# Quad-wise placing of split queries and keys, and projections moved between the row units, in an attention and routed feed-forward layer

## The diff under test

Pair 0 (heads 0 to 7) is placed one quad at a time: copies of 64 KB for quad 0 of all four units, then those for quad 1. Some of each go through GpSimd's queue, the others through SyncE's. The rows of `qs` and `ks` are ordered dimension first (row = 6 x dimension + term), so a copy writes every sixth row rather than 16 neighbours; the host orders the weight columns to fit. Pair 1's four projections leave the head: two stand among the first scores (before scores 1 and 5), two between row units of quad 1; ScalarE reads their banks twice and GpSimd makes all of their remaining parts. In the head, only three projections precede the first two row units, and the value projections are given out one tile at a time between row units. The loads of x, of the query and of the key weights are split, the mask load shrinks from 512 KB to 64 KB with a GpSimd memset for its zeros, and the loads of the second pair's weights, of `wout`, of `x_rows` and of the feed-forward weights are issued later. The first maxima are sent from ScalarE's queue. The nine products at the very start whose result nobody reads are gone. The first turn of the maxima comes after a different number of units.

```diff
...
-PROJ = [("qk", g) for g in range(4)] + [("v", r) for r in range(VUNITS)] + [("qk", g) for g in range(4, 8)]
+EARLY = 4
+PROJ = [("qk", g) for g in range(EARLY)] + [("v", r) for r in range(VUNITS)]
 PROJ_BANKS = 4
-WARM = 9
+WARM = 0
...
+LATE_PROJECTIONS = [(1, 0, 2), (1, 1, 1)]
+SPARE = 2
+SPARE_AT = {1: EARLY, 5: EARLY + 1}
...
-INTRO = [("qk", 0), ("qk", 1), ("qk", 2), ("qk", 3), ("v", 0), ("v", 1), ("row", 0), ("v", 2), ("row", 1), ("row", 2),
-         ("v", 3), ("row", 3), ("row", 4), ("qk", 4), ("row", 5), ("row", 6), ("qk", 5), ("row", 7), ("row", 8),
-         ("qk", 6), ("row", 9), ("row", 10), ("qk", 7), ("row", 11), ("row", 12), ("sums", 0)]
+INTRO = [("qk", 0), ("qk", 1), ("qk", 2), ("row", 0), ("row", 1), ("qk", 3), ("v", 0), ("row", 2), ("v", 1), ("row", 3),
+         ("v", 2), ("row", 4), ("v", 3), ("row", 5), ("v", 4), ("row", 6), ("v", 5), ("row", 7), ("v", 6), ("row", 8),
+         ("v", 7), ("row", 9), ("row", 10), ("sums", 0), ("row", 11), ("row", 12)]
+TAKEN = [("rest", 0), ("low", 0), ("rest", 1), ("low", 1), ("rest", 2), ("low", 2), ("row", 0), ("row", 1), ("rest", 3),
+         ("row", 2), ("low", 3)] + [("row", k) for k in range(3, 13)]
...
+        def pool_places(g, j, i):
+            part = TERMS[i][QKUNITS[g][2]]
+            if j == 0:
+                last_high = max(n for n, term in enumerate(TERMS) if term[QKUNITS[g][2]] == 0)
+                return part == PARTS - 1 or i == last_high
+            return part > 0
+        def place_early(eng, g, j, i):
+            _, c, which = QKUNITS[g]
             to = ks if which else qs
-            done = pool_placed[c] if pool_places(g, i) else placed[pair][c]
-            eng.dma_start(to[i * HD:(i + 1) * HD, c, pair * PAIR:(pair + 1) * PAIR, :],
-                          parts[:, g % 4, TERMS[i][which], :]).then_inc(done, 16)
+            done = pool_placed[j][c] if pool_places(g, j, i) else placed[j][c]
+            half = P // 2
+            eng.dma_start(to[i:TROWS:len(TERMS), c, j * QUAD:(j + 1) * QUAD, :],
+                          parts[j * half:(j + 1) * half, g, TERMS[i][which], :]).then_inc(done, 16)
+        def place_late(eng, g, i):
+            _, c, which = QKUNITS[g]
+            to = ks if which else qs
+            eng.dma_start(to[i:TROWS:len(TERMS), c, PAIR:HEADS, :],
+                          parts[:, g % 4, TERMS[i][which], :]).then_inc(placed[2][c], 16)
...
-                sp.dma_start(x_t[:, c, :, :], x_t_d[:, c, :, :]).then_inc(x_t_loaded[c], 16)
+                for k in range(KC):
+                    sp.dma_start(x_t[:, c, k, :], x_t_d[:, c, k, :]).then_inc(x_t_loaded[c][k], 16)
             sp.dma_start(wv[:, :, :], wv_d).then_inc(wv_loaded, 16)
-            for kind, i in INTRO:
-                if kind == "qk":
-                    place(i)
-                    if i == 3:
-                        sp.dma_start(x_rows[:, :, :], x_rows_d).then_inc(x_rows_loaded, 16)
-                        sp.dma_start(ffn[:, :], ffn_d).then_inc(ffn_loaded, 16)
-            for j in range(QUADS):
+            for g in range(EARLY):
+                place_first(g, 0)
+            sp.dma_start(wout[:, :, :], wout_d).then_inc(wout_loaded, 16)
+            sp.dma_start(wqk[:, 2:4, :, :], wqk_d[:, 2:4, :, :]).then_inc(wqk_loaded[2], 16)
+            for g in range(EARLY):
+                place_first(g, 1)
+            place_second(4)
+            send_max(sp, 0, 1)
+            place_second(5)
+            place_second(6)
+            send_max(sp, 1, 0)
+            place_second(7)
+            sp.dma_start(x_rows[:, :, :], x_rows_d).then_inc(x_rows_loaded, 16)
+            sp.dma_start(ffn[:, :], ffn_d).then_inc(ffn_loaded, 16)
+            for j in range(1, QUADS):
...
+            pool.memset(causal[:, 0:SEQ - P], 0.0).then_inc(zeros_made, 1)
...
-            for g in range(4):
-                pool.wait_ge(hi_done, g + 1)
-                for i in range(len(TERMS)):
-                    if pool_places(g, i):
-                        place_term(pool, g, i)
-            for g in range(4, len(QKUNITS)):
-                pool.wait_ge(hi_done, g + 1)
-                pool.wait_ge(whole_kept, g - 3)
+            for j in range(2):
+                for g in range(EARLY):
+                    for part, done in enumerate((hi_done, mid_done, lo_done)):
+                        mine = [i for i, term in enumerate(TERMS)
+                                if term[QKUNITS[g][2]] == part and pool_places(g, j, i)]
+                        if mine:
+                            pool.wait_ge(done, g + 1)
+                        for i in mine:
+                            place_early(pool, g, j, i)
+            def split_late(g):
+                pool.wait_ge(whole_kept, g - EARLY + 1)
                 pool.tensor_tensor(rest[:, g % 2, :], rest[:, g % 2, :], parts[:, g % 4, 0, :],
                                    ALU.subtract).then_inc(rest_done, 1)
-                if g == MAX_SENT_BEFORE:
-                    send_max(pool, 0, 0)
+                pool.wait_ge(rest_done, g + 1)
+                pool.tensor_copy(parts[:, g % 4, 1, :], rest[:, g % 2, :]).then_inc(mid_done, 1)
...
+            split_late(EARLY)
             for j in range(QUADS):
                 for st, (c, kt) in enumerate(STEPS):
+                    if j == 0 and st in (3, 5, 7):
+                        split_late(EARLY + (3, 5, 7).index(st) + 1)
...
+            def high_late(g):
+                c = QKUNITS[g - EARLY][1]
+                made = late_bank(g)
+                act.wait_ge(qk_made, g + 1)
+                for j in range(2):
+                    act.wait_ge(placed[j][c], PLACED[j])
+                    act.wait_ge(pool_placed[j][c], POOL_PLACED[j])
+                act.activation(parts[:, g % 4, 0, :], made, ACT.Copy).then_inc(hi_done, 1)
+                act.wait_ge(lo_done, g - 1)
+                act.activation(rest[:, g % 2, :], made, ACT.Copy).then_inc(whole_kept, 1)
...
-            act.dma_start(wqk[:, 0:2, :, :], wqk_d[:, 0:2, :, :]).then_inc(wqk_loaded[0], 16)
+            for i in range(2):
+                act.dma_start(wqk[:, i, :, :], wqk_d[:, i, :, :]).then_inc(wqk_loaded[i], 16)
             act.dma_start(ident[:, :], const_d[:, 0:P]).then_inc(const_loaded, 16)
-            act.dma_start(causal[:, :], const_d[:, P:P + SEQ]).then_inc(const_loaded, 16)
-            act.dma_start(wqk[:, 2:4, :, :], wqk_d[:, 2:4, :, :]).then_inc(wqk_loaded[1], 16)
-            act.dma_start(wout[:, :, :], wout_d).then_inc(wout_loaded, 16)
+            act.dma_start(causal[:, SEQ - P:SEQ], const_d[:, P:2 * P]).then_inc(const_loaded, 16)
...
+                elif i < VUNITS - 1:
                     keep_v(i)
+            send_max(act, 0, 0)
+            keep_v(VUNITS - 1)
...
+                if g < EARLY:
+                    to = proj_bank(PROJ.index(("qk", g)))
+                    if g == 2:
+                        pe.wait_ge(rest_done, g)
+                else:
+                    to = late_bank(g)
+                    if g == EARLY:
+                        pe.wait_ge(wsum_kept, 1)
+                    elif g < EARLY + SPARE:
+                        pe.wait_ge(whole_kept, g - EARLY)
+                pe.wait_ge(wqk_loaded[which if pair == 0 else 2], 16)
...
-                pe.wait_ge(placed[j // 2][c], PLACED[j // 2])
-                if j == 0:
-                    pe.wait_ge(pool_placed[c], POOL_PLACED)
+                if (heads, qt) == UNITS[c][0]:
+                    wait_for_heads(pe, j, c)
...
+                if n in SPARE_AT:
+                    project_qk(SPARE_AT[n])
...
+    wqk = wqkv[:, :, 0:2 * HD].reshape(2, PAIR, KC, P, 2, HD)
+    by_quad = wqk[0].reshape(2, QUAD, KC, P, 2, HD).transpose(3, 4, 2, 0, 5, 1).reshape(P, 1, 2, KC, P)
+    by_pair = wqk[1].transpose(2, 3, 1, 4, 0).reshape(P, 1, 2, KC, P)
+    wqk = np.concatenate([by_quad, by_pair], axis=1).reshape(P, 4, KC, P)
...
-    causal = np.zeros((P, SEQ), np.float32)
-    causal[:, SEQ - P:] = np.where(np.arange(P)[:, None] >= np.arange(P)[None, :], 0.0, NEG)
+    causal = np.where(np.arange(P)[:, None] >= np.arange(P)[None, :], 0.0, NEG).astype(np.float32)
...
```

More of the change, by code:

```diff
@@ L61 @@
          [((h,), qt) for qts in ((4, 7), (5, 6)) for h in range(QUAD) for qt in qts]]
-MAX_SENT_BEFORE = 5
-TURN_LAG = 2
+TURN_LAG = 3
+FIRST_TURN_LAG = 2
 POOL_SUMS = [(CHUNKS - 1, 1), (CHUNKS - 1, 3)]
@@ L109, in row_items @@
             for i, (heads, qt) in enumerate(UNITS[c]):
-                if i == TURN_LAG and (j or c):
+                if i == (TURN_LAG if j or not c else FIRST_TURN_LAG) and (j or c):
                     items.append(("turn", j if c else j - 1, 1 - c))
+                if (j, c, i) in LATE_PROJECTIONS:
+                    items.append(("qk", EARLY + SPARE + LATE_PROJECTIONS.index((j, c, i))))
                 items.append(("unit", j, heads, qt))
@@ L119, in row_cost @@
 def row_cost(item):
+    if item[0] == "qk":
+        return 0
```

(135 more changed lines are left out.)

## What the kernel has to compute

```python
qkv = einsum('bsd,ndh->bnsh', x, W_qkv); q, k, v = split(qkv, 3, axis=-1)      # x (8, 1024, 256), 16 heads of 16
attn = softmax(einsum('bnqh,bnkh->bnqk', q, k) / 4 + causal_mask, axis=-1)
out = einsum('bnqk,bnkh->bnqh', attn, v).reshape(B, -1, S)
x = layernorm(x + einsum('bds,nhd->bsd', out, W_out))                          # W_out enters through its sums over n, h
# then: x_mixed = 3-tap mix of x along s; 9 paths of 256 -> 64 -> 256, one path chosen per token by an argmax;
x = layernorm(x + layernorm(x + chosen_path(x_mixed)))                         # with gamma and beta on the inner one
```

## Baseline

| | before |
|---|---|
| median of 3 runs | 255.16 us (255.09 to 255.32) |
| span of the profiled execution, slowest core | 253.3 us |
| the profiled execution's cores | 247.8 to 253.3 us |
| TensorE busy | 200.8 us (79%) |
| VectorE busy | 161.7 us (64%) |
| ScalarE busy | 127.5 us (50%) |
| GpSimd busy | 67.1 us (27%) |
| moved by DMA | 15.35 MB |
| `placed <- parts` copies on SyncE's queue | 40 of 128 KB |
| the same on GpSimd's queue | 8 of 128 KB |

### Its profile

The page is one execution under the profiler, slowest core; times in us unless marked ns, Lnnn a source line. Parts: engine busy times, 40 slices in busy tenths (PEclk is TensorE's granted clock), DMA queues, the critical chain, the costliest instruction groups (busy, mean ns, idle before and its releaser), DMA issues.

```text
span 253.3 us, 3633 instructions; the slowest of 8 cores (247.8 to 253.3 us)
## 1 busy us (share of the span) xinstructions
PE 200.8 (79%) x1166; PEld 101.5 (40%) x1166; DVE 161.7 (64%) x459; ACT 127.5 (50%) x284; POOL 67.1 (27%) x103
## 2 busy tenths in 40 slices
PE   6495039893897999999999999989417899998950
PEld 6144027341332333333333333222016786777740
DVE  3043014973969878698887888215598459587985
ACT  1044001452424877787777778899408863323120
POOL 0061000275102031221453035215834311112133
PEclk9999657998559999999999999999955899999995
DMA  5979999999980000022002010023100000001011
GB/s 80 299 138 118 113 117 189 338 124 119 125 96 2 5 0 3 13 36 50 0 0 44 13 45 0 12 43 83 23 20 1 3 0 0 21 3 41 1 63 44
DMA packets 13962, 15.35 MB, mean 61 GB/s; under 512 B 4449, under 2 KB 11841, under 8 KB 13684
## 3 DMA queue, kind: packets, MB, share of 16 engines
q1 hardware_dynamic: 12705, 12.48, 29.6%
q0 software_dynamic: 512, 1.16, 3.8%
q10 hardware_dynamic: 726, 1.47, 2.1%
HBM read 6.26 MB, written 1.15 MB: 29 GB/s over the span
## 4 chain that ended last, share of the span: by engine, by line
PE 58%; DVE 16%; DMA 10%; ACT 7%; issue 5%; POOL 1%; SPq 1%; POOLq 0%; DVEq 0%; ACTq 0%
PE ps_o L750 13%; PE ps_m L717 11%; PE ps_s L773 9%; DVE shown L587 7%; PE ps_h L1293 6%; DMA ks<-parts 6%; PE ps_s L673 4%; DMA wqk<-wqk_d 4%; PE ps_y L1333 4%; ACT probs L553 3%; PE ps_t L1333 2%; PE ps_o L673 1%; PE ps_s L685 1%; PE ps_k L1318 1%; PE ps_m L726 1%
## 5 line engine op out<-in xcount | busy, mean ns | idle before, releaser
L553 ACT ACTIVATE probs<-ps_s 128x512 f32<-128x512 f32 (+3 forms) x171 | 77.4, 512 | 33.9 <-PE ps_s L773 32.6
L587 DVE CUSTOM_DVE_ANT_0 shown<-ps_m,causal 128x640 bf16<-128x640 f32 (+3 forms) x96 | 80.9, 888 | 20.3 <-PE ps_m L717 19.8
L717 PE MATMUL ps_m<-ks,qs 96*128 96x512 bf16 (+3 forms) x192 | 49.8, 352 | 17.0 <-DMA ks<-parts 13.7
L773 PE MATMUL ps_s<-qs,ks 99*128 99x512 bf16 (+3 forms) x171 | 49.0, 341 | 4.4 <-issue 4.1
L482 POOL TENSOR_SCALAR_AFFINE_SELECT probs<-probs 128x512 f32<-128x512 f32 x32 | 20.4, 637 | 87.8 <-ACT probs L553 87.7
L750 PE MATMUL ps_o<-probs,vq 128*32 128x512 f32 (+3 forms) x384 | 41.6, 507 | 2.1 <-ACT probs L553 1.2
L773 PEld LDWEIGHTS ps_s<-qs,ks 99*128 99x128 bf16 x171 | 15.6, 99 | 45.9 <-ACT probs L553 28.5
L717 PEld LDWEIGHTS ps_m<-ks,qs 96*128 96x128 bf16 x192 | 17.4, 103 | 35.1 <-issue 17.3
L1293 PE MATMUL ps_h<-xm,ffn_weights 128*128 128x256 f32 (+1 forms) x100 | 23.8, 381 | 0.9 <-DVE xm L1133 0.9
L583 DVE TENSOR_REDUCE mx<-ps_m 128x4 f32<-128x512 f32 (+1 forms) x8 | 7.5, 954 | 21.4 <-PE ps_m L726 21.4
L1293 PEld LDWEIGHTS ps_h<-xm,ffn_weights 128*128 128x128 f32 x100 | 17.7, 217 | 3.4 <-DVE xm L1133 1.3
(11 more groups left out here) (110 smaller groups left out, 247.6 us busy)
## 6 DMA issues: line engine op xcount, KB each, us to landing
qs<-parts SPq DMA_DIRECT2D x20, 128.0 KB, 9.1
ks<-parts SPq DMA_DIRECT2D x20, 128.0 KB, 12.3
ffn_weights<-ffn_d SPq DMA_DIRECT2D x1, 1555.0 KB, 26.6
x_t<-x_t_d SPq DMA_DIRECT2D x2, 512.0 KB, 9.2
x_rows<-x_rows_d SPq DMA_DIRECT2D x1, 1024.0 KB, 19.9
heads_in<-o_sb SPq DMA_DIRECT2D x12, 64.0 KB, 2.5
sums_in<-inverse_d SPq DMA_DIRECT2D x3, 256.0 KB, 3.3
wqk<-wqk_d ACTq DMA_DIRECT2D x2, 256.0 KB, 10.2
```

The source lines that it names most:

```text
L553: act.activation(probs[:, (NST * j + st) % PB, h, 0:width], score_bank(n)[:, 0:width], ACT.Exp, scale=SCALE)\
L587: taken = dve.tensor_tensor_reduce(out=shown[:, k % 2, i * CHUNK:i * CHUNK + width], in0=unit[:, i * CHUNK:i * CHUNK + width], in1=causal[ ...
L717: return pe.matmul(out, qs[0:TROWS, c, j * QUAD + h, q], ks[0:TROWS, kc, j * QUAD + h, 0:wide], start=start, stop=stop)
L773: pe.matmul(score_bank(n)[:, 0:width], ks[0:MROWS, kt // CT, j * QUAD + h, kt % CT * P:(kt % CT + 1) * P], qs[0:MROWS, c, j * QUAD + h, of ...
```

## On the chip

New time over old: 0.9367, so faster.

| | before | after |
|---|---|---|
| median | 255.12 us of 4 runs (254.76 to 255.32) | 238.39 us of 4 runs (237.09 to 238.82) |
| ratio | | 0.9367, 95% interval 0.931 to 0.9423 |
| profiled execution, slowest core | 253.3 us | 236.5 us |
| first row unit on TensorE | 36.0 us | 20.3 us |
| first score | 61.6 us | 40.4 us |

The kernel is 16.7 us faster.

A forecast was written before the change was run, and what follows sets the result against it. The prediction took placing DMAs to bound the head and TensorE the middle. Minus 16 us to the first score, minus 1 for loads, plus 7, plus 2 and minus 3 sum to minus 11: 244 us, range 238 to 252.

The forecast's parts named there:

- 16 us gained until the first score: Head: first row unit about 13 us earlier, plus 3 of the 4.14 us gap before the first score; minus 16 us.
- 1 us for the smaller first loads: Start of the kernel: the smaller first loads give about 1 us.
- 6 us given back: After the head: pair 1's projections plus 7 us, ScalarE and GpSimd stalls plus 2, TensorE's clock minus 3.
- The first row unit needs 12 copies of 64 KB, at 120 GB/s 6.6 us: Head: 0.79 MB of copies before the first row unit, which starts at 22 to 24 us, about 13 us earlier.
- The 13 items are paced by VectorE, and 3 of the 4.14 us before the first score are gained: Head: its items take no longer than now; maxima on a queue with little ahead gain 3 of 4.14 us.
- 12 copies of 64 KB in place of 12 of 128 KB, the halving: Head: the first row unit needs 12 copies of 64 KB, not 128 KB; part of its about 13 us gain.
- Pair 1's projections give back 7 us, ScalarE and GpSimd 2, the clock returns 3: Middle: four projections enter TensorE's busy stretch, plus 7 us; double reading and splitting stall exponentials, plus 2; higher clock, minus 3.
- the clock's term: After the gap before the first scores: TensorE's clock, 0.57 from 60 to 70 us, stays higher, minus 3 us.
- The unused products are worth nothing: Start of the kernel: the products ended long before the first projection, weights landing at 9.77 us; worth nothing.
- The way to a slower time: GpSimd's late splitting and pair 1's copies hold up exponentials, second maxima and quad 2's rows; 257 us, slower at 0.07.
- The 257 us named for that way: Kernel time if stalls from late splitting and pair 1's copies add 18 us to the projections' 7.

## Review

### Why the prediction was right on the direction and the range, and short on the size

I forecast 244 us, 238 to 252 us. It came to 238.39 us, only 0.4 us inside the range. The signs of the terms were right, and the part of the change that did most, the order of the destination rows, had no term at all.

The main cause of the outcome is where the placing copies write. A copy fills 16 of the 96 rows of `qs` or `ks`. With the kernel before and one line changed, so that it writes every sixth row instead of 16 neighbours, the kernel took 241.72 us: about 13 of the 16.7 us. In the window from 24 to 30 us, with all DMA engines busy, the rate rose from 116 to 208 GB/s. With the whole change but neighbouring rows put back, the kernel took 245.89 us. The two parts overlap: alone they are worth about 13 and 9 us, together 16.7, since both shorten the same waits for copies.

That last kernel, the change without its new row order, is the one that my sum describes. The sum was 16 us gained until the first score, 1 us for the smaller first loads, 6 us given back: 244 us. Its first row unit came 14.4 us earlier than before (13 forecast), its first score 16.2 us earlier (16 forecast), it gave back 6.8 us until the feed-forward part, and it took 245.89 us. The other 7.5 us of the outcome are the rows.

Within the rest of the change, two parts were measured by taking each back with the rows spread: halving the copies (4.6 us) and the second queue (3.3 us). Without the halving the kernel took 242.96 us, no less than the kernel before with only its rows spread (241.72 us), so once the rows are spread the reordering pays only together with the halving. The moved projections, the split loads and the later loads were not run alone.

Step by step:

- **"The first row unit needs 12 copies of 64 KB, at 120 GB/s 6.6 us": this step failed.** It carried the rate of before over to a change of destination rows. The row order had no term of its own, here or for the copies behind. The first row unit came at 20.35 us, not at 22 to 24, a gain of 15.7 and not 13 us; with neighbouring rows it came at 21.6 us, so the rows are worth 1.3 us at this point and most of their 7.5 us further on. The 12.3 us from issue to landing that the step started from is a median over both pairs; the copies into `ks` issued from 18 to 24 us took 14.4 us. In the chain of waits of the first row unit stand 5 issues of 0.6 us and a last copy of 3.08 us, so the issuing limits as much as the rate. With all copies on one queue the kernel took 241.68 us.
- **"The 13 items are paced by VectorE, and 3 of the 4.14 us before the first score are gained": too small.** From first row unit to first score it was 25.6 us before and 20.1 us after, so 5.5 us and not 3 were gained there. Most of that is again the destination rows. With those alone the stretch was 20.2 us (23.8 us with everything but them), and the maxima landed 3.4 us after issue instead of 9.1, on the same queue as before. The DMA engines were no longer full: their share was 0.73 to 0.76 from 34 to 54 us, and 1.03 to 1.11 in the kernel before.
- **12 copies of 64 KB in place of 12 of 128 KB, the halving: right, and worth more than its effect on the first row unit.** With pair 0 placed whole, the kernel took 242.96 us, 4.6 us more: the first row unit came 2.3 us later, and the last copy of the second chunk then started 3.5 us later and took 5.22 us instead of 3.25.
- **"Pair 1's projections give back 7 us, ScalarE and GpSimd 2, the clock returns 3": nearly right in the sum, with the clock's term at half its size.** Between the first score and the feed-forward part 127.5 us became 131.6, so 4.1 us were given back and not 6. The two windows show where, of before and then of after:

```profile
61.60:70.00 8.40, 7.74 (x24) 2.80 (x25) 6.61 (x13) 3.50 (x8) 1.05 (x2) 0.50 1.14 121
70.00:90.00 20.00, 18.39 (x108) 6.27 (x107) 15.96 (x46) 10.43 (x23) 2.13 (x4) 0.87 0.25 30
90.00:189.00 99.00, 86.88 (x623) 29.91 (x621) 70.24 (x189) 72.34 (x169) 32.33 (x46) 0.98 0.13 25
sum 127.40, PE 113.02 PEld 38.97 DVE 92.80 ACT 86.27 POOL 35.51; mean PE 37.67 PEld 12.99 DVE 30.93 ACT 28.76 POOL 11.84
```

```profile
40.35:50.00 9.65, 8.20 (x34) 3.29 (x32) 7.94 (x17) 4.92 (x12) 4.05 (x5) 1.00 0.31 83
50.00:70.00 20.00, 17.68 (x107) 6.87 (x111) 16.09 (x43) 11.90 (x25) 7.16 (x9) 1.00 0.35 94
70.00:172.00 102.00, 88.32 (x630) 30.06 (x625) 71.22 (x193) 73.17 (x171) 35.57 (x50) 0.97 0.20 55
sum 131.65, PE 114.20 PEld 40.23 DVE 95.25 ACT 89.98 POOL 46.79; mean PE 38.07 PEld 13.41 DVE 31.75 ACT 30.00 POOL 15.60
```

  TensorE is busy only 1.2 us longer (114.20 against 113.02), though the moved projections alone are 7.5 us in it. The granted clock was 0.50 in the first 8.4 us and 0.87 in the next 20, and is now 1.00 throughout the first 30 us. TensorE's idle time grew by 3.0 us (17.4 against 14.4). I sized the clock's return at 3 us; 7.5 less 1.2 leaves about 6 us, which I put down to the clock for the most part. This split is an estimate from the traces and not run.
- **"The unused products are worth nothing": right.** With the nine put back the kernel took 238.49 us. The reason holds less well: that the weights land long after them is so in the kernel before (9.77 us), while with the nine put back into the kernel after the weights landed at 5.2 us on the slowest core, 0.4 us after their end, and TensorE then waited for x until 9.89 us.
- **The way to a slower time** was that late splitting and pair 1's copies hold up exponentials, maxima and quad 2's rows. With neighbouring rows the stretch from first score to feed-forward part is 134.3 us, not 131.6. That fits, but it was not separated from the clock, which was 0.66 there from 44 to 54 us. With spread rows no such loss shows. The 257 us named for that way do not follow from the sum either: 18 us of stalls on top of its terms make 260 us.

Summed: 15.7 us at the first row unit, 5.5 us to the first score, less 4.1 us, is 17.1 us, and 16.7 us in the time.

### What to carry to other kernels

When a change alters which partitions a DMA writes, don't price it by the old rate (here 116 GB/s became 208). Ask how many rows apart its partitions lie, and test that one line alone, since here it was worth more than all the reordering around it (about 13 us alone, against 9). Copies that fill the DMA engines also delayed a small copy issued beside them on another queue (12 KB in 9.1 us against 3.4). Once copies are quick, count their issues per queue (nine in a row at 0.62 us here, before a copy of 1.99 us).

### What the runs showed of the hardware

- Copies of 128 KB inside SBUF in rows of 1 KB, with all 16 DMA engines busy (slowest core, from 24 to 30 us, in which two loads from HBM are issued too; DMA share 1.11 to 1.12): 116 GB/s into 16 neighbouring partitions, 203 GB/s into 16 partitions two apart, 208 GB/s six apart. Over the 8 cores from 21 to 25 us the means are 126, 209 and 224 GB/s. Two apart is nearly as good as six. With pair 0 placed whole in the kernel after, and copies six apart, the DMA engines moved 245 GB/s from 16 to 22 us (share 1.04).
- The load of `x_rows`, 1 MB from HBM, issued behind such copies, landed 19.9 us after its issue with neighbouring rows in the copies, and 8.5 us with only the rows of the copies changed.
- Issues follow one another on SyncE's queue at 0.62 to 0.64 us for copies of 64 KB and at 0.66 us for copies of 128 KB. Having 20 of the 48 copies of pair 0 on GpSimd's queue was worth 3.3 us. With every copy on SyncE's queue, nine issues of 0.62 us each stood on the chain of waits ahead of the first row unit; in the kernel after there are five.
